# A macaron block on one core: batch 1's key and value products from rounded halves, and another order in two passes

### What does this kernel compute?

```python
def ffn(x):                                   # x: 1024 x 256
    shared = (sigmoid(x @ shared_gate.T) * (x @ shared_up.T)) @ shared_down.T
    comb   = top2(softmax(x @ router_w.T))    # 8 experts of 176, all computed
    he     = sigmoid(xb @ wg) * (xb @ wu)     # bf16
    return x + shared + sum_e(comb * (he @ wd))
def rwkv(x):
    h  = layernorm(x) * g1 + b1; hh = shift_by_one_row(h)
    k, v, r = (mix(h, hh, m) @ W.T for m, W in ((mk, Wk), (mv, Wv), (mr, Wr)))
    x  = x + sigmoid(r) * wkv(k, v) @ Wo.T    # wkv: e2 = exp(min(k + first, ..)), a / b
    h  = layernorm(x) * g2 + b2; hh = shift_by_one_row(h)
    return x + sigmoid(mix(h, hh, cmr) @ Wcr.T) * (silu(mix(h, hh, cmk) @ Wkey.T) @ Wval.T)
x = x + 0.5 * ffn(layernorm(x)); x = x + rwkv(layernorm(x)); x = x + 0.5 * ffn(layernorm(x))
```

### What does the change do?

- Batch 1's k and v products: ScalarE rounds the k and v weights (in batch 0's time) and the two mixed activations, GpSimd and VectorE subtract to get the lower halves, and TensorE makes 24 products of rounded halves in place of the f32 products. Batch 0's stay f32.
- First pass: `spread_comb(0)` comes after `shared(1, 0)` and `expert(0, 10)` on TensorE, `down_shared(0)` waits for the copy of the spread weights, and the parts of the combination, the copies of the transposed activations and the lower halves stand elsewhere in the lists of VectorE, ScalarE and GpSimd.
- Third pass: the same kind of moves, and GpSimd's `split_shared(2, ...)` waits for the first lower half of pass 3's activations.
- Batch 0's wkv: `times_comb` and the two chunks of `key_part`, `wkv_part`, `rwkv_part` are interleaved otherwise.
- The first batch's rows come in four transfers on two queues, not in two on one; the statistics wait for each.

```diff
         rwkv = ww_rel
+
+        kv_w_hi, kv_w_lo = (w[:, 1].rearrange("p k s -> p (k s)") for w in (actT_hi, actT_lo))
+        kv_hi, kv_lo = ([w[:, KH * n:KH * (n + 1), :] for n in range(2)] for w in (silu_hi, silu_lo))
         inner_first = mixed[:].rearrange("p w k s -> p (w k s)").bitcast(bf16)[:, 0:EC * S].rearrange("p (c s) -> p c s", s=S)
...
-        def x_half(b, h):
-            return x_d[b].rearrange("(t p) h -> p t h", p=P)[:, 2 * h:2 * h + 2, :]
+        def x_tile(b, t):
+            return x_d[b].rearrange("(t p) h -> p t h", p=P)[:, t, :]
...
         def _(sp):
-            for h in range(2):
-                sp.dma_start(X[:, 0, 2 * h:2 * h + 2, :], x_half(0, h)).then_inc(x0_loaded[h], 16)
+            for t in (0, 2):
+                sp.dma_start(X[:, 0, t, :], x_tile(0, t)).then_inc(x0_loaded[t], 16)
             sp.dma_start(shared_gu, shared_gu_d).then_inc(shared_loaded, 16)
...
+            def split_kv_weights():
+                pool.wait_ge(kv_w_hi_ready, 1)
+                g.tensor_tensor(kv_w_lo, kv_w[:].rearrange("p w k m -> p (w k m)"), kv_w_hi.bitcast(f32),
+                                ALU.subtract).then_inc(kv_w_lo_ready, 1)
+
             def split_value_weights(n):
...
                     if j == 0:
-                        pool.wait_ge(shared_down_lo_ready, 1)
+                        pool.wait_ge(pool_normed_ready, T)
                     if j == 1:
...
             inv_std(POOL_NORM)
+            split_shared(0, 0)
+            split_shared(0, 1)
             pool.wait_ge(shared_down_hi_ready, 1)
...
                             ALU.subtract).then_inc(shared_down_lo_ready, 1)
-            split_shared(0, 0)
-            split_shared(0, 1)
             for h in range(2):
...
             split_key_weights(2)
+            split_kv_weights()
             inv_std(3)
...
             inv_std(7)
+            pool.wait_ge(actT_lo_ready, KH * 3 + 1)
             split_shared(2, 0)
...
-            def r_sigmoid(b):
+            def round_kv_weights():
+
+                act.wait_ge(kv_loaded, 16)
+                a(kv_w_hi, kv_w[:].rearrange("p w k m -> p (w k m)"), ACT.Copy).then_inc(kv_w_hi_ready, 1)
+
+            def round_mixed(w):
+
+                act.wait_ge(val_step, 2)
+                for k in range(KH):
+                    act.wait_ge(mixed_ready, 3 * KH + KH * w + (KH if w == 2 else k + 1))
+                    a(kv_hi[w - 1][:, k, :], mixed[:, w, k, :], ACT.Copy).then_inc(kv_hi_ready, 1)
+
+            def r_sigmoid(b, chunks=range(KH)):
                 n = STEP["r", b, 0]
...
                     act.wait_ge(gain_ready, KH * b)
-                for k in range(KH):
+                for k in chunks:
                     filled(n, k)
...
+            act.dma_start(X[:, 0, 1, :], x_tile(0, 1)).then_inc(x0_loaded[1], 16)
             act.dma_start(ident[:, :], ident_d).then_inc(ident_loaded, 16)
+            act.dma_start(X[:, 0, 3, :], x_tile(0, 3)).then_inc(x0_loaded[3], 16)
             act.dma_start(vec[:, :, :], vec_d).then_inc(vec_loaded, 16)
...
             expert(0, 6)
+            copy_hi(1, 0)
             round_shared(0, 1)
-            copy_hi(1, 0)
-            expert(0, 7)
             copy_hi(1, 1)
-            expert(0, 8)
+            experts(0, 7, 9)
             copy_bf(1, 0)
             expert(0, 9)
-            copy_comb(0)
             copy_bf(1, 1)
...
             expert(0, 10)
+            copy_comb(0)
             round_shared(1, 0)
...
             k_exp(0)
-            experts(1, 8, EC)
+            experts(1, 8, 10)
+            round_kv_weights()
+            expert(1, 10)
             half_residual(1)
...
             keep_inner_norm(4)
-            r_sigmoid(1)
+            round_mixed(1)
+            r_sigmoid(1, [0])
+            round_mixed(2)
+            r_sigmoid(1, [1])
             load_exp_table(1)
...
             copy_hi(3, 1)
-            expert(2, 7)
+            experts(2, 7, EC)
             copy_bf(3, 0)
-            expert(2, 8)
             copy_bf(3, 1)
-            experts(2, 9, EC)
-            half_residual(2, [0, 1])
             copy_comb(2)
             shared(3, 0)
+            half_residual(2, [0, 1])
             round_shared(3, 0)
...
                 for t in tiles:
+                    if q == 0:
+                        dve.wait_ge(x0_loaded[t], 16)
                     v.bn_stats(stats[:, q, t, :], src[:, b, t, :]).then_inc(bn_done, 1)
...
-            def key_part(b):
+            def split_mixed(w):
+
+                for k in range(KH):
+                    dve.wait_ge(kv_hi_ready, KH * (w - 1) + k + 1)
+                    v.tensor_tensor(kv_lo[w - 1][:, k, :], mixed[:, w, k, :], kv_hi[w - 1][:, k, :].bitcast(f32),
+                                    ALU.subtract).then_inc(kv_lo_ready, 1)
+
+            def key_part(b, chunks=range(KH)):
...
                     dve.wait_ge(wo_made, 2 * b)
-                for k in range(KH):
+                for k in chunks:
                     filled(n, k)
...
             for h in range(2):
-                dve.wait_ge(x0_loaded[h], 16)
                 take_stats(0, X, (2 * h, 2 * h + 1))
...
             v.tensor_copy(ident_bf[:, :], ident[:, :]).then_inc(consts_ready, 1)
-            dve.wait_ge(vec_loaded, 16)
-            v.tensor_scalar(first_rel[:, :], vec[:, FIRST, :], -NO_HISTORY, None, ALU.add).then_inc(consts_ready, 1)
             dve.wait_ge(transposed, KH)
...
             finish_half(1, 1)
+            dve.wait_ge(vec_loaded, 16)
+            v.tensor_scalar(first_rel[:, :], vec[:, FIRST, :], -NO_HISTORY, None, ALU.add).then_inc(consts_ready, 1)
             shared(0, 0)
...
             shared(0, 1)
-            expert(0, 5)
-            combine_weights(0, 6, 8)
-            expert(0, 6)
-            split_actT(1, [0])
-            expert(0, 7)
-            combine_weights(0, 8, PARTS)
-            split_actT(1, [1])
-            experts(0, 8, 10)
-            times_comb(0, 0, 4)
+            experts(0, 5, 7)
+            split_actT(1)
+            experts(0, 7, 10)
+            combine_weights(0, 6, PARTS)
             shared(1, 0)
             expert(0, 10)
+            times_comb(0, 0, 4)
             shift_logits(1)
...
             expert(1, 7)
-            key_part(0)
             times_comb(1, 0, 3)
-            wkv_part(0, [0])
+            key_part(0, [0])
             times_comb(1, 3, 5)
-            wkv_part(0, [1])
-            rwkv_part(0)
+            key_part(0, [1])
+            for k in range(KH):
+                wkv_part(0, [k])
+                rwkv_part(0, [k])
             experts(1, 8, 10)
...
             mix(1, 2)
+            split_mixed(1)
+            split_mixed(2)
             key_part(1)
...
             split_actT(3, [1])
-            expert(2, 8)
-            combine_weights(2, 6, 8)
-            experts(2, 9, EC)
-            combine_weights(2, 8, PARTS)
+            experts(2, 8, 10)
+            combine_weights(2, 6, PARTS)
+            expert(2, 10)
             times_comb(2, 0, 4)
...
                     pe.wait_ge(shared_down_lo_ready, 1)
+                    pe.wait_ge(comb_all_ready, 1)
                 pe.wait_ge(shared_inner_lo_ready, 2 * j + 2)
...
                                   start=(k == 0), stop=(k == KH - 1))
+                    last.then_inc(ring_filled, 1)
+
+            def kv_split(w):
+
+                n = STEP["rkv"[w], 1, 0]
+                w_hi, w_lo = (x.rearrange("p (w k m) -> p w k m", w=2, k=KH)[:, w - 1] for x in (kv_w_hi, kv_w_lo))
+                pe.wait_ge(kv_w_lo_ready, 1)
+                pe.wait_ge(kv_hi_ready, KH * w)
+                for m in range(KH):
+                    ring_free(n, m)
+                    ms = slice(m * P, (m + 1) * P)
+                    for k in range(KH):
+                        mm(ring_bank(n, m)[:, :], w_hi[:, k, ms], kv_hi[w - 1][:, k, :], start=(k == 0), stop=False)
+                    for k in range(KH):
+                        mm(ring_bank(n, m)[:, :], w_lo[:, k, ms], kv_hi[w - 1][:, k, :], start=False, stop=False)
+                    for k in range(KH):
+                        if m == 0:
+                            pe.wait_ge(kv_lo_ready, KH * (w - 1) + k + 1)
+                        last = mm(ring_bank(n, m)[:, :], w_hi[:, k, ms], kv_lo[w - 1][:, k, :],
+                                  start=False, stop=(k == KH - 1))
                     last.then_inc(ring_filled, 1)
...
             experts(0, 7, 10)
+            shared(1, 0)
+            expert(0, 10)
             pe.wait_ge(consts_ready, 4)
             spread_comb(0)
-            shared(1, 0)
-            expert(0, 10)
             transpose_logits(1)
...
             value(0, 1)
-            for w in range(3):
-                rkv(w, 1)
+            rkv(0, 1)
+            kv_split(1)
+            kv_split(2)
             key(0, 2)
...
             key(0, 3)
```

(6 more changed lines are left out.)

### What did one profiled run look like?

How to read it: one execution, slowest core, us unless ns; L and a number is a source line. 1 busy time by engine, 2 the same in 40 slices (tenths; PEclk the granted TensorE clock), 3 DMA queues, 4 the chain that set the end, 5 groups by cost and what they waited for, 6 DMA issues and landing times.

```text
span 195.5 us, 3061 instructions
## 1 busy us (share of the span) xinstructions
PE 183.4 (94%) x1014; PEld 128.9 (66%) x1014; DVE 151.9 (78%) x367; ACT 113.2 (58%) x199; POOL 69.7 (36%) x100
## 2 busy tenths in 40 slices
PE   7689969989898999999999999999999998999994
PEld 2345538944343898898448798898987436874393
DVE  2898887988959989899347999476867996878943
ACT  3268868757597263467547262537874786667500
POOL 3778964251066310600554500455005810041000
PEclk9999999999999999999999999999999999999999
DMA  5999940000000000000000000000000000011003
GB/s 154 290 251 224 407 179 3 2 0 3 0 0 2 2 3 0 0 0 0 0 3 0 0 0 3 2 0 2 3 0 0 0 0 3 0 43 66 0 3 107
DMA packets 4351, 8.59 MB, mean 44 GB/s; under 512 B 496, under 2 KB 2672, under 8 KB 4080
## 3 DMA queue, kind: packets, MB, share of 16 engines
q1 hardware_dynamic: 3328, 6.16, 8.3%
q0 software_dynamic: 720, 2.16, 5.8%
q10 hardware_dynamic: 288, 0.08, 0.2%
HBM read 9.51 MB, written 1.05 MB: 54 GB/s over the span
## 4 chain that ended last, share of the span: by engine, by line
PE 72%; DVE 8%; issue 4%; ACT 2%; DVEq 0%
PE bank L1314 18%; PE bank L1387 11%; PE bank L1372 10%; PE bank L1444 9%; PE bank L1327 8%; PE bank L1358 5%; PE bank L1410 4%; PE bank L1398 4%; PE bank L1281 2%; DVE inner L919 2%; DVE mixed L919 2%; ACT sig_bf L623 1%; ACT hT L567 1%; DVE delta L960 1%; DVE e_inv L963 1%
## 5 line engine op out<-in xcount | busy, mean ns | idle before, releaser
L1327 PE MATMUL bank<-actT_bf,expert_gu 128*128 128x512 bf16 x176 | 42.4, 380 | 2.1 <-DVE inner L919 0.9
L623 ACT ACTIVATE sig_bf<-bank 128x512 bf16<-128x512 f32 x44 | 26.0, 597 | 16.2 <-PE bank L1327 14.2
L1327 PEld LDWEIGHTS bank<-actT_bf,expert_gu 128*128 128x128 bf16 x176 | 15.7, 97 | 24.7 <-DVE inner L919 3.9
L372 POOL TENSOR_TENSOR rstd<-var_eps,minus_half 128x2 f32<-128x2 f32 x16 | 12.0, 748 | 20.3 <-DVE var_eps L843 17.2
L1444 PE MATMUL bank<-val_hi,silu_hi 128*128 128x256 f32 x64 | 18.5, 289 | 0.1
L1444 PE MATMUL bank<-val_hi,silu_lo 128*128 128x256 f32 x64 | 18.1, 283 | 0.0
L1444 PE MATMUL bank<-val_lo,silu_hi 128*128 128x256 f32 x64 | 18.1, 283 | 0.0
L919 DVE TENSOR_TENSOR inner<-sig_bf,bank 128x512 bf16<-128x512 bf16 x22 | 14.8, 682 | 2.3 <-ACT sig_bf L623 2.3
L919 DVE TENSOR_TENSOR mixed<-sig_bf,bank 128x512 bf16<-128x512 bf16 x22 | 14.7, 681 | 1.3 <-ACT sig_bf L623 1.2
L1038 DVE TENSOR_TENSOR inner<-inner,bank 128x512 f32<-128x512 f32 x16 | 10.4, 683 | 6.8 <-ACT inner L689 6.7
L826 DVE BATCH_NORM_STATS2 stats<-X 128x6 f32<-128x256 f32 x32 | 12.0, 416 | 3.1 <-DMA X<-in_x 2.9
(11 more groups left out here) (130 smaller groups left out, 439.5 us busy)
## 6 DMA issues: line engine op xcount, KB each, us to landing
expert_gu<-in_expert_gu POOLq DMA_DIRECT2D x3, 384.0 KB, 5.3
X<-in_key SPq DMA_DIRECT2D x1, 1024.0 KB, 5.9
val_stage<-in_val SPq DMA_DIRECT2D x1, 1024.0 KB, 8.1
result<-X SPq DMA_DIRECT2D x3, 256.0 KB, 2.2
expert_down<-in_expert_down POOLq DMA_DIRECT2D x1, 704.0 KB, 8.1
X<-in_x SPq DMA_DIRECT2D x2, 256.0 KB, 3.5
X<-in_x SPq DMA_DIRECT2D x1, 512.0 KB, 9.5
kv_w<-in_rkv SPq DMA_DIRECT2D x1, 512.0 KB, 4.8
```

The costliest lines, as they stand in the source:

```text
L372: g.tensor_tensor(rstd[:, q, 0, tiles], var_eps[:, q, 0, tiles], minus_half[:, tiles], ALU.pow).then_inc(rstd_ready, 1)
L623: a(sig_bf[:, n % 2, :], ring_bank(n, 0)[:, :], ACT.Sigmoid).then_inc(act_read_ring, 1)
L1327: last = mm(ring_bank(n, side)[:, :], expert_gu[:, c, side, k, :], actT_bf[:, j % 2, k, :], start=(k == 0), stop=(k == KH - 1))
```

### What were the times without the change?

| | |
|---|---|
| time, median of 3 | 197.19 us |
| profiled execution, its own time | 197.36 us |
| span of its trace | 195.5 us |
| TensorE matmul busy | 183.4 us (94%) |
| VectorE busy | 151.9 us (78%) |
| ScalarE busy | 113.2 us (58%) |
| GpSimd busy | 69.7 us (36%) |
| TensorE clock granted | full in all 40 slices |

### Did it help?

Run time went up by 1.9%.

| | before | after |
|---|---|---|
| time, median | 197.19 us (197.18 to 197.21, 4 runs) | 201.03 us (199.45 to 202.23, 4 runs) |
| ratio to before | | 1.0186, 95% interval 1.0148 to 1.0224 |
| profiled execution, its own time | 197.36 us | 201.17 us |
| span of its trace | 195.5 us | 199.4 us |
| TensorE matmul busy | 183.4 us | 184.3 us |

A forecast was written before the change was run, and what follows sets the result against it. The prediction took TensorE, busy for 94% of the span, as the bound. Its terms, 1.4 + 1.1 + 0.7 + 0.3 + 0.4 = 3.9 us saved, less 0.2 for returning waits, gave 193.5 us, range 192.2 to 195.0.

The forecast's parts named there:

- The start: First rows, for which VectorE waits 2.92 us: quarter transfers on two queues should bring them some 0.4 us sooner.
- Batch 1's products from halves: Batch 1's key and value products on TensorE: 24 rounded matmuls, 5.5 us, replace about 6.9 us, saving 1.4 us.
- The first pass: TensorE's waits in the first pass: the new order should win 1.1 of about 1.5 us.
- Batch 0's interleaving: Output projection's wait: interleaving batch 0's multiplications should win 0.3 of 0.6 us.
- The third pass: TensorE's waits in the third pass: the new order should win 0.7 of 0.8 us, ScalarE's copies delaying some sigmoids.
- The way to the other side: Batch 1's projection waits some 2 us and TensorE stalls for first-pass spread weights: 197.8 us; chance of slower 0.04.

### Why was the prediction wrong?

- **The start: wrong, and the main cause.** The prediction put the rows 0.4 us sooner, by halving each transfer and using two queues; it did not ask when the last of the four would go out. Three of the four quarters did come sooner (statistics from 3.29 us, against 4.12), but the statistics need the last one, and that was ready at 9.60 us. With the rest of the change kept and the old two transfers put back, the kernel took 195.91 us instead of 201.03; with the new start alone in the kernel before, 202.74 us instead of 197.29. So the start costs about 5.1 to 5.5 us: 4.1 us of wait (first transposes at 10.91 us instead of 6.83), and about 1 us of slow clock after it.
- **What makes the last quarter late** is, for 2.7 us of it at least, what it shares the transfer engines with. ScalarE issued it at 1.65 us, third on its queue, when GpSimd's expert weights (640 KB, from 1.26 us) and the shared product's weights (384 KB, from 1.63) had begun to go out; before, the issue of both halves had begun by about 1.2 us. With the expert weights held back, the quarter was ready at 6.92 us instead of 9.60, and between 4 and 5 us 64 of its 128 packets went instead of 20, while in each kernel every queue at work moved about as many packets as the others. That is 2.7 us of the lateness, shown by a run; the rest, against the 4.4 to 4.9 us at which an early fourth quarter was ready, is put down to the shared product's weights by the trace alone. With all quarters on one other queue, those issued at about 1.6 and 2.1 us were ready at 7.48 and 9.80; with the quarter and the unit matrix exchanged on ScalarE's queue, the quarter was ready by 4.9 us and the unit matrix kept TensorE waiting until 10.25. In all these runs the late piece was also third or fourth on its queue, and no run issued a third piece early. The Trainium skill says in "DMA: Bandwidth & Descriptors", section "Issuing engines are not separate DMA queues", that transfers of all issuing engines end up on the same 16 DMA engines and interleave there, and that several issuers save only issue time. These runs agree: 9.60 us beside the expert weights, 6.92 without them, on the same queue.
- **The clock: not in the sum.** TensorE stood idle for 4.35 us ahead of the first transposes, after which the granted clock was 0.50 (1.2 GHz) from 10 to 14 us; before, with a wait of 0.74 us, it stayed at 1.00. With 16 more matmuls of zeros, which kept TensorE busy to 10.4 us, the rows were as late but the first experts took 3.57 us instead of 4.47.
- **Batch 1's products from halves: right.** 1.4 us was forecast from 24 matmuls of 0.229 us against 6.9 us; the stretch with its neighbours shrank by 1.25 us (13.15 to 11.90). The subtractions filled VectorE's wait, as said, and the output projection did not wait.
- **The first pass: the step failed.** 1.1 us was forecast. The shared product and the last expert did bring 0.9 us (down products at 33.96 us instead of 34.90 with the old start), but 1.3 us was lost from there to the next transposes (43.60 us instead of 43.27, late where the down products had been early), most of it around those down products. The multiplications by the spread weights now began behind GpSimd's subtractions and took 2.22 and 1.43 us in place of 1.23 and 0.95, and the down products waited 0.60. The prediction asked only whether the weights come in time, not what GpSimd would do at that time. The Trainium skill, "SBUF — State Buffer", section "Who interferes with whom", says that a VectorE instruction with two SBUF inputs contends with a GpSimd instruction that reads SBUF. The trace agrees, and shows that the order decides which of the two is longer: the multiplication took 2.22 us where it began 0.16 us behind GpSimd's, and 1.23 us in the kernel before, where it began 0.49 us ahead and GpSimd's subtraction took 1.89 us instead of about 1.28. How much of the 1.3 us this makes was not tried.
- **Batch 0's interleaving: wrong in sign.** 0.3 us was forecast as won; 0.4 us was lost, with the old start, on the way to batch 1's r product, 0.28 of it by the output projection (63.86 us after transposes at 43.60, against 63.25 and 43.27). In the trace one multiplication took 1.80 us beside GpSimd instead of 0.77 (the mean of two before), and an expert waited 0.51 us for its bank. No run put this order back alone.
- **The third pass: right.** 0.7 us was forecast, 0.85 came (with the old start, spread weights 1.30 us early, where the transposes ahead had been 0.45 early).
- **The way to the other side** that the prediction named, a late projection of batch 1 and a stall at the new wait for the spread weights, did not happen; the main loss came from the start, which the prediction had only as a small gain. Against the forecast of 193.5 us the miss is 7.5 us: about 5.5 for the start (0.4 won turned into 5.1 lost), 1.5 in the first pass, 0.7 in batch 0, with the rest nearly cancelling.

### What carries over to other kernels?

An input that everything waits for is best issued in few pieces, ahead of the bulk loads of every queue: each issue took 0.4 to 0.5 us here, so cutting two transfers in four, with another load between, pushed the last piece's issue from about 1.2 to 1.65 us, behind the weights of 1.26, and the piece that comes last is the one that counts. The wait of TensorE for this input was paid twice, by 4.1 us of wait and by about 1 us of slow clock after it. When work of VectorE is moved, look at what GpSimd runs at the new place, and which of the two begins first.

### What did the runs show of the hardware?

A transfer of 64 KB took 2.9 us from issue to landing when it was issued at 1.17 us, and 8.6 us when it was issued at 1.64 us, on the same queue, with one more transfer of 128 KB ahead of it there. A quarter of the rows (128 KB) that was issued at 1.65 us was ready at 9.60, and two that were issued on another queue at about 1.6 and 2.1 us were ready at 7.48 and 9.80. Three queues at work at once moved 26, 21 and 20 packets in a microsecond, though their packets held 2, 3 and 1 KB: the transfer with the smallest packets got the fewest bytes. With the change TensorE was at work again from 10.91 us, and the granted clock was still 0.50 from 12 to 14 us.
